# The gate product in fp32, in four strips of 32 queries, read from a whole fp32 copy of the turned x1

**Trace summary.** The page is one execution under the profiler, slowest core; times in us unless marked ns, Lnnn a source line. Parts: engine busy times, 40 slices in busy tenths (PEclk is TensorE's granted clock), DMA queues, the critical chain, the costliest instruction groups (busy, mean ns, idle before and its releaser), DMA issues.

```text
span 109.2 us, 2986 instructions; the slowest of 8 cores (107.4 to 109.2 us)
## 1 busy us (share of the span) xinstructions
PE 100.0 (92%) x1217; PEld 88.9 (81%) x1217; DVE 65.9 (60%) x189; ACT 50.9 (47%) x95; POOL 37.5 (34%) x71
## 2 busy tenths in 40 slices
PE   4999989849989899897999999999999999999990
PEld 3768647747769788696999999799999989899990
DVE  5667999069647979795523288847127816525211
ACT  4328075980877784728653323385522460142100
POOL 6127398476996747606200004500000450000000
PEclk9999999975999999999999999999999999999999
DMA  2999999303412042343100053441010001100011
GB/s 44 260 260 380 246 213 346 54 3 84 114 36 55 16 107 65 81 112 76 48 6 0 0 123 80 112 126 52 16 41 0 0 0 51 48 3 0 0 48 48
DMA packets 6799, 9.15 MB, mean 84 GB/s; under 512 B 1055, under 2 KB 5024, under 8 KB 6658
## 3 DMA queue, kind: packets, MB, share of 16 engines
q1 hardware_dynamic: 6786, 8.97, 31.2%
HBM read 4.91 MB, written 1.05 MB: 55 GB/s over the span
## 4 chain that ended last, share of the span: by engine, by line
PE 68%; SPq 11%; DVE 10%; issue 4%; ACT 3%; DMA 2%; ACTq 0%
SPq L256 11%; PE fb L852 6%; PE fb L853 6%; PE fb L854 5%; PE fb L879 5%; PE fb L619 5%; PE fb L881 5%; PE fb L880 5%; PE sc L778 4%; PE fb L861 3%; DVE nmr L1067 2%; PE sc L722 2%; DMA qs<-ql 2%; PE fb L691 2%; PE my L814 2%
## 5 line engine op out<-in xcount | busy, mean ns | idle before, releaser
L852 PE MATMUL fb<-x1h,wi 128*128 128x256 f32 x64 | 18.6, 291 | 0.0
L879 PE MATMUL fb<-wo,hh 128*128 128x256 f32 x64 | 18.6, 290 | 0.0
L1147 DVE SCALAR_TENSOR_TENSOR hl<-fb,hh 128x512 fp32r<-128x512 f32 x16 | 10.9, 684 | 12.4 <-ACT hh L557 12.4
L880 PE MATMUL fb<-wo,hh 128*128 128x256 f32 x64 | 17.9, 279 | 0.0
L881 PE MATMUL fb<-wo,hl 128*128 128x256 f32 x64 | 17.9, 279 | 0.0
L853 PE MATMUL fb<-x1l,wi 128*128 128x256 f32 x64 | 17.8, 278 | 0.0
L854 PE MATMUL fb<-x1h,wi 128*128 128x256 f32 x64 | 17.8, 278 | 0.0
L557 ACT ACTIVATE hh<-fb 128x512 fp32r<-128x512 f32 x16 | 9.6, 597 | 17.5 <-PE fb L861 17.5
L852 PEld LDWEIGHTS fb<-x1h,wi 128*128 128x128 f32 x64 | 12.1, 189 | 0.2
L853 PEld LDWEIGHTS fb<-x1l,wi 128*128 128x128 f32 x64 | 12.1, 189 | 0.0
L879 PEld LDWEIGHTS fb<-wo,hh 128*128 128x128 f32 x64 | 12.0, 188 | 0.0
(11 more groups left out here) (160 smaller groups left out, 237.2 us busy)
## 6 DMA issues: line engine op xcount, KB each, us to landing
xt<-x SPq DMA_DIRECT2D x4, 256.0 KB, 7.7
wi_raw<-wiT SPq DMA_DIRECT2D x2, 512.0 KB, 7.5
wo_raw<-woT SPq DMA_DIRECT2D x1, 1024.0 KB, 12.7
qs<-qh SPq DMA_DIRECT2D x16, 64.0 KB, 2.0
y<-x SPq DMA_DIRECT2D x8, 128.0 KB, 1.7
qm<-bT SPq DMA_DIRECT2D x4, 128.0 KB, 2.6
qm<-qh SPq DMA_DIRECT2D x4, 128.0 KB, 3.0
qs<-ql SPq DMA_DIRECT2D x8, 64.0 KB, 2.0
```

What stands on the lines that cost most here:

```text
L852: pe.matmul(out, wi[:, 0, k, c], x1h[:, f % 2, k, :], start=k == 0, stop=False)
L879: pe.matmul(o, hh[:, i, c], wo[:, i, 0, :], start=i == 0, stop=False)
L880: pe.matmul(o, hh[:, i, c], wo[:, i, 1, :], start=False, stop=False)
L1147: dve.scalar_tensor_tensor(hl[:, 2 * i:2 * i + 2, :], pairs_of(fb[i]), 0.0, hh[:, 2 * i:2 * i + 2, :].bitcast(F32), ALU.max, ALU.subtract) ...
```

**Starting point.**

| what | value |
|---|---|
| time, median of 3 runs | 110.66 us (109.83 to 110.87) |
| profiled execution, its own time | 111.17 us |
| span of its slowest core (core 5) | 109.2 us |
| spans of the 8 cores | 107.4 to 109.2 us |
| TensorE matmul busy | 100.0 us, 92% |
| TensorE weight load busy | 88.9 us, 81% |
| VectorE busy | 65.9 us, 60% |
| ScalarE busy | 50.9 us, 47% |
| GpSimd busy | 37.5 us, 34% |
| chain that ended last | PE 68%, DMA issue on SyncE 11%, DVE 10%, issue 4%, ACT 3% |

**Computes.**

```python
x = x + tanh(g_xattn) * attention(layernorm(x), ctx)      # 16 heads, 64 keys
h = layernorm(x)                                          # "x1n" in the kernel
logits = h @ gate_W.T + gate_b                            # 8 experts
top1   = argmax(softmax(logits))
base   = h @ wi_W.T + wi_b                                # 1024 hidden
for i in range(8):                                        # rank 4 each
    lora  = (h @ lora_A[i].T) @ lora_B[i].T
    out  += (top1 == i) * (relu(base + lora) @ wo_W.T + wo_b)
x = x + tanh(g_ffn) * out
```

**Change tried.** gA, the split weights of the gate, goes away with its two preparing instructions. ScalarE makes, beside x1h, a second copy x1f of the whole bank in fp32, and x1l, on VectorE, is made after it. The gate product takes x1f and the raw fp32 weights (40 columns instead of 80) in 16 strip matmuls of 32 queries each, in place of 8 matmuls of 128 queries; each strip writes its own 32 partitions. VectorE adds the bias in one instruction where it had two. The order of the calls on every engine stays.

```diff
@@ -100,7 +100,6 @@
         wi = sb("wi", [P, 2, KT, F], F32R)
         wo = sb("wo", [P, FT, 2, D], F32R)
         loraB = sb("loraB", [P, F], F32R)
-        gA = sb("gA", [P, KT, 2, GW], F32R)
         bT = sb("bT", [P, U * T], F32R)
 
 
@@ -128,6 +127,7 @@
         xt, x1 = sb("xt", [P, U, NT, D]), sb("x1", [P, U, NT, D])
         xn, x1n = sb("xn", [P, NT, D]), sb("x1n", [P, NT, D])
         xh, xl = sb("xh", [P, KT, T], F32R), sb("xl", [P, KT, T], F32R)
+        x1f = sb("x1f", [P, KT, T])
         x1h, x1l = sb("x1h", [P, 2, KT, T], F32R), sb("x1l", [P, 2, KT, T], F32R)
         qh, ql = sb("qh", [P, KT, T], F32R), sb("ql", [P, KT, T], F32R)
         qm = sb("qm", [P, U - PARTS, SIDES, KT, T], F32R)
@@ -148,7 +148,6 @@
 
 
         top, first = sb("top", [P, NT]), sb("first", [P, NT])
-        lg_hi = sb("lg_hi", [P, NT, GW])
         one_er = sb("one_er", [P, E, R])
         um, u3 = sb("um", [P, NT, ER]), sb("u3", [P, NT, TERMS, ER])
         uc = sb("uc", [P, NT, P], F32R)
@@ -161,9 +160,9 @@
         sc = [bank("sc0"), bank("sc1")]
         mx, my = bank("mx"), bank("my")
         v_ps = my[:, 0:D]
-        gate_ps = my[:, 0:NT * 2 * GW].rearrange("p (t a g) -> p t a g", t=NT, a=2)
-        lg = gate_ps[:, :, 0, :]
-        eqt = my[:, NT * 2 * GW:NT * (2 * GW + E)].rearrange("p (t e) -> p t e", t=NT)
+        gate_ps = my[:, 0:NT * GW].rearrange("p (t g) -> p t g", t=NT)
+        lg = my[:, NT * GW:2 * NT * GW].rearrange("p (t g) -> p t g", t=NT)
+        eqt = my[:, 2 * NT * GW:NT * (2 * GW + E)].rearrange("p (t e) -> p t e", t=NT)
         ucT_ps = my[:, T:2 * T]
         nmT_ps = [sc[0][:, 0:T]] * PARTS + [mx[0:H, 0:T]] * (U - PARTS)
 
@@ -183,7 +182,7 @@
             sem(n) for n in ("const_done", "clear_done", "ones_done", "ident_done", "one_hot"))
         both_one, both_done, vone_done = sem("both_one"), sem("both_done"), sem("vone_done")
         bT_hi, bT_done, km_one = sem("bT_hi"), sem("bT_done"), sem("km_one")
-        tanh_done, wob_done, gA_hi, gA_done = (sem(n) for n in ("tanh_done", "wob_done", "gA_hi", "gA_done"))
+        tanh_done, wob_done = (sem(n) for n in ("tanh_done", "wob_done"))
         wq_hi, wq_done, wi_hi, wi_done, wo_hi, wo_done = (sem(n) for n in ("wq_hi", "wq_done", "wi_hi", "wi_done", "wo_hi", "wo_done"))
         lb_hi, lb_done = sem("lb_hi"), sem("lb_done")
         warm_done, gb_done = sem("warm_done"), sem("gb_done")
@@ -207,8 +206,8 @@
         x1n_done = Events(sem("x1n_done"), NT)
 
 
-        x1T_full, x1h_done, x1l_done = (Events(sem(n)) for n in ("x1T_full", "x1h_done", "x1l_done"))
-        gate_full, gate_hi, gate_read = Events(sem("gate_full")), Events(sem("gate_hi")), Events(sem("gate_read"))
+        x1T_full, x1h_done, x1f_done, x1l_done = (Events(sem(n)) for n in ("x1T_full", "x1h_done", "x1f_done", "x1l_done"))
+        gate_full, gate_read = Events(sem("gate_full")), Events(sem("gate_read"))
         route = Events(sem("route"), NT + 2)
         u_hi, u_lo, um_done, uc_done = Events(sem("u_hi")), Events(sem("u_lo")), Events(sem("um_done"), NT), Events(sem("uc_done"))
         ucT_full, ucT_done = Events(sem("ucT_full")), Events(sem("ucT_done"))
@@ -344,10 +343,6 @@
                 for c in (slice(0, F // 2), slice(F // 2, F)):
                     pool.tensor_tensor(wi[:, 1, k, c], wi_raw[:, k, c], wi[:, 0, k, c].bitcast(F32), ALU.subtract).then_inc(wi_done, 1)
 
-            def gate_weight_low():
-                pool.wait_ge(gA_hi, 1)
-                pool.tensor_tensor(gA[:, :, 1, :], g_raw, gA[:, :, 0, :].bitcast(F32), ALU.subtract).then_inc(gA_done, 1)
-
             def lowrank_low():
                 pool.wait_ge(lb_hi, 1)
                 pool.tensor_tensor(loraB[0:LLOW, :], lb_raw[0:LLOW, :], loraB[0:LLOW, :].bitcast(F32), ALU.subtract).then_inc(lb_done, 1)
@@ -416,7 +411,6 @@
             wi_low(0)
             rstd_x(2)
             wi_low(1)
-            gate_weight_low()
             rstd_x1(0)
             keys_high(1)
             lowrank_low()
@@ -468,9 +462,8 @@
                 act.wait_ge(k_in, DMA)
                 act.activation(tg, tg, ACT.Tanh).then_inc(tanh_done, 1)
 
-            def gate_weight_high():
+            def gate_bias():
                 act.wait_ge(k_in, DMA)
-                act.activation(gA[:, :, 0, :], g_raw, ACT.Copy).then_inc(gA_hi, 1)
                 act.wait_ge(clear_done, 1)
                 act.activation(gb_b[:, 0:E], gb_c, ACT.Copy).then_inc(gb_done, 1)
 
@@ -546,6 +539,8 @@
             def split_x1(a):
                 x1T_full.wait(act, a)
                 act.activation(x1h[:, a % 2, :, :], pairs_of(my), ACT.Copy).then_inc(x1h_done.sem, 1)
+                gate_full.wait(act, a - 1)
+                act.activation(x1f[:, :, :], pairs_of(my), ACT.Copy).then_inc(x1f_done.sem, 1)
 
             def lowrank_rows(a):
                 ucT_full.wait(act, a)
@@ -572,7 +567,7 @@
             split_queries(1)
             wi_high(1)
             normalize_x(2)
-            gate_weight_high()
+            gate_bias()
             bias_high(1)
             split_x(2)
             lowrank_weight()
@@ -815,14 +810,13 @@
                 last.then_inc(x1T_full.sem, 1)
 
             def gate(a, t):
-                if a == 0:
-                    pe.wait_ge(gA_done, 1)
+                x1f_done.wait(pe, a)
                 x1l_done.wait(pe, a)
-                out = my[:, t * 2 * GW:(t + 1) * 2 * GW]
                 for k in range(KT):
-                    g = gA[:, k, :, :].rearrange("p a g -> p (a g)")
-                    pe.matmul(out, x1h[:, a % 2, k, t * P:(t + 1) * P], g, start=k == 0, stop=False)
-                    last = pe.matmul(out, x1l[:, a % 2, k, t * P:(t + 1) * P], g, start=False, stop=k == KT - 1)
+                    for q in range(PT):
+                        part = slice(q * PR, (q + 1) * PR)
+                        last = pe.matmul(my[part, t * GW:(t + 1) * GW], x1f[:, k, t * P + q * PR:t * P + (q + 1) * PR], g_raw[:, k, :],
+                                         start=k == 0, stop=k == KT - 1)
                 if t == NT - 1:
                     last.then_inc(gate_full.sem, 1)
 
@@ -1109,7 +1103,7 @@
                                           ).then_inc(v_done, 1)
 
             def split_x1(a):
-                x1h_done.wait(dve, a)
+                x1f_done.wait(dve, a)
                 dve.tensor_tensor(x1l[:, a % 2, :, :], pairs_of(my), x1h[:, a % 2, :, :].bitcast(F32), ALU.subtract).then_inc(x1l_done.sem, 1)
 
             def routing(a):
@@ -1119,9 +1113,7 @@
                     dve.wait_ge(ones_done, 3)
                 gate_full.wait(dve, a)
                 ucT_full.wait(dve, a - 1)
-                dve.tensor_tensor(lg_hi[:, :, :], lg, gb_b[:, :].unsqueeze(1).to_broadcast([P, NT, GW]), ALU.add).then_inc(gate_hi.sem, 1)
-                gate_hi.wait(dve, a)
-                dve.tensor_tensor(lg, gate_ps[:, :, 1, :], lg_hi[:, :, :], ALU.add).then_inc(gate_read.sem, 1)
+                dve.tensor_tensor(lg, gate_ps, gb_b[:, :].unsqueeze(1).to_broadcast([P, NT, GW]), ALU.add).then_inc(gate_read.sem, 1)
                 gate_read.wait(dve, a)
                 dve.tensor_reduce(top[:, :], lg[:, :, 0:E], AX_X, ALU.max).then_inc(route.sem, 1)
                 dve.tensor_copy(u3[:, :, 0:2, :].bitcast(F32R), lg[:, :, E:GW].unsqueeze(2).to_broadcast([P, NT, 2, ER])).then_inc(u_hi.sem, 1)
```

**Predicted.** TensorE was taken to set the time around the gate, with waits for x1l, uc and query DMAs. Units 0 to 3 gave +0.1, 0, +0.1 and about -0.1 us, summing to +0.1: 110.7 us, range 109.8 to 111.6.

**Outcome.** Run time went up by 2.7%.

The change made the kernel slower: 113.68 us (median of 4 runs, 112.83 to 113.75) against 110.77 us (4 runs, 109.83 to 111.61), ratio 1.0274 with a 95% interval of 1.0186 to 1.0361. The prediction was 110.7 us in a range of 109.8 to 111.6. The ratios are meant for runs outside the chip's slower state, in which the cores of a die run at a lower clock; as the loss found here lowers the clock of some cores itself, the medians of all runs are given beside them.

The account below looks back on a forecast made before the run.

Parts of the forecast that it names:

- Unit 1: the gate saves 0.5 us, and the wait for the query DMAs grows by the same amount: Unit 1's gate: x1l has slack, so 0.5 us is saved, but the 0.8 us query-DMA wait grows equally and returns it.
- Unit 0: +0.6 for the copy, -0.5 for the gate, +0.1 us, which the query DMAs inherit: Unit 0's gate, where TensorE already waits for x1l: net +0.1 us, passed to unit 2's queries and their DMA chain.
- The strips take 0.4 us, so a gate saves 0.5: Each unit's gate: 16 strips of 40 columns take about 0.4 us against 0.89, saving 2.0 us in four units.
- Unit 2: +0.1 us: Unit 2's gate: x1l ends just before it, so the copy's +0.6 and the gate's -0.5 again give +0.1 us.
- Unit 3: +0.6 - 0.5 - 0.25, about -0.1 us: Unit 3's path through x1l, gate and routing to uc: copy +0.6, gate -0.5, one VectorE addition fewer -0.25 us.
- No change from the preparation of the gate weights: The gate weights' preparation: it lies in idle time, so removing it gives nothing.
- The strongest slower way, strips at half the rate, 112.2 us: Gates: strips at half the attention values' rate save nothing; units 0, 2, 3 pay 0.6 + 0.6 + 0.35 us. Slower by over 1%: 0.21.

**Why the prediction was wrong.**

**The main cause of the slowdown, which no term of the prediction held, is a load of TensorE's code that moved onto the last query DMA.** The kernel went from 110.77 to 113.68 us. The fp32 strips are 64 matmul and weight-load records a unit where the old gate had 16. By the end of unit 1's gate that is 96 records more, and the code load, one packet of 16 KB, that used to come at 54 to 56 us now comes at 49 to 51 us. There the last transfer of unit 2's low queries (their low halves, ql) is under way. From its issue to its landing this took 3.18 us instead of 2.00 on the slowest core, and TensorE waited up to 2.7 us at the scores of unit 2 instead of up to 1.4. On four of the eight cores the granted clock then fell to the lower level for 3.4 us, which made the stretch from these scores to turn_lowrank of unit 1 5.4 us long instead of 3.85. The slowest core sets the time, so it counts what both did together: 2.7 of that core's 3.0 us.

Three runs show it. The changed kernel with 48 more strips ahead of turn_lowrank of unit 0, which put the load elsewhere, took 112.19 us against 114.41 for the changed kernel itself on that chip. The kernel before with 24 extra strips at that place, and nothing else of the change, took 1.6% longer by its ratio, though its four runs are spread from 0.3 to 3.1 us above; with the same strips after the DMAs it took 0.15% longer, within its interval.

The traces also show how the load does it. Its packet sits on one of the 16 DMA engines that carry the transfer, and the landing counts all 16. On one core of the changed kernel the load ran from 0.91 to 1.97 us after the issue: 60 of the 64 data packets had started by 1.7 us, the other four started only from 1.97 us on, and 15 of the 16 semaphore increments came by 2.02 us, the last at 2.95. So the data themselves waited behind the load. Its last 4-byte packet started at 2.24 us, 0.7 us before the increment, where in the kernel before it is 0.3 us. The Trainium skill ("DMA: Bandwidth & Descriptors", Queues, rings and completion order) says that a DMA's semaphore write lands only after every earlier write of that DMA engine, across its queues. That would fit these further 0.4 us; no run here isolates it.

What is not shown is why the clock fell on some cores and not on others after waits of the same length.

Step by step:

- *Unit 1: the gate saves 0.5 us, and the wait for the query DMAs grows by the same amount.* This is the step that failed. It took the landing for fixed. The landing itself moved, by 0 to 1.9 us from core to core, though its bytes and its place in the order were the same; only the count of TensorE's instructions had changed. On the two cores where the load came too late to touch the transfer, the step held: the stretch from the first low-query DMA to the scores was 3.95 us, as before.
- *Unit 0: +0.6 for the copy, -0.5 for the gate, +0.1 us, which the query DMAs inherit.* The two terms held: +0.49 and -0.40 us in the mean of the cores. The inheritance did not: from the first turn of x1 to the first low-query DMA it was 17.38 us instead of 17.57, as the later steps gave more back than the gate lost. With the copy alone in the kernel before, turn_lowrank of unit 0 came no later after the turn of x1 (6.4 us in both).
- *The strips take 0.4 us, so a gate saves 0.5.* Slightly mis-sized: a gate took 0.43 to 0.49 us where the old one had 0.81 to 0.91, so it saves 0.4 us. The strips were priced at the rate of the attention values, 64 records in 0.77 us.
- *Unit 2: +0.1 us.* It was +0.4: the gate came 0.73 us later after turn_lowrank of unit 1, and 0.32 us came back behind it. Of the 0.4 us, 0.2 arose around the gate, where the copy cost 0.5 and the shorter gate gave back 0.4, and 0.2 ahead of the turn of x1, where the change alters no call.
- *Unit 3: +0.6 - 0.5 - 0.25, about -0.1 us.* Held: +0.62 and -0.71 us.
- *No change from the preparation of the gate weights.* Nothing in the traces contradicts it.
- *The strongest slower way, strips at half the rate, 112.2 us.* It did not happen, and the loss was larger than it. The mechanism on the slow side was another one.

A second term was missing too, and it is small. With the changed kernel each output or hidden matmul of 256 columns is followed by the next after 119.0 ns, with the kernel before after 116.9 ns (means from turn_lowrank of unit 1 to the end, 297 such steps a core). Over 297 steps that is 0.6 us. All four traces of the changed kernel, with and without extra strips, have 119.0, and all four of the kernel before, with extra strips or with the copy, have 116.9, so neither the copy nor the count of instructions makes it. Which part of the rest does, the fp32 gate or the place of the tiles in memory, stays open. It accounts for the 0.2 us ahead of the turn of x1 in unit 2, and for the growth of the last stretch, from turn_lowrank of unit 3 to the end (13.28 against 13.13 us in the mean, where the slower steps alone add 0.22).

The compute path alone, from the scores to the end when neither the landing nor the clock interferes, is +0.6 us (56.06 against 55.48 us in the mean of the cores, the changed kernel with 48 early strips against the kernel before). The prediction had summed it to about nothing for units 2 and 3, and copy, gates and routing do nearly cancel there; the slower steps are what is left. By these 0.6 us alone the time would be about 111.4 us, inside the range, but the changed kernel with 48 early strips was 0.8 us over the kernel before by the medians and 1.3 us by the ratio, which is at the range's upper end or past it.

**What to carry to other kernels.**

Adding or taking TensorE instructions moved the later code loads here, and each holds one DMA engine for about 1 to 2 us. Before costing such a change, look in the DMA view where the loads lie and which late, critical transfers they could meet. After it, compare landing times of equal DMAs core by core: 1 us more of waiting there was followed on some cores by a fall of the clock that cost 1.5 us on top. When a difference is larger than the traced instructions explain, pad the instruction stream at a place where the engine waits anyway. That moves the loads and changes little else, and a control pad after the suspect tells the two apart.

**What the runs showed of the hardware.**

- A code load of TensorE is one packet of 16 KB on one DMA engine and took 0.9 to 2.0 us. In the four traces in which it met the last low-query transfer (64 KB), it delayed the landing on all 20 cores on which it started 0.3 to 1.4 us after the transfer's issue, on 2 of the 8 on which it started 1.4 to 1.7 us after it, and on none of the 4 on which it started later. What waits is the share of the data that goes through the same DMA engine.
- The load in question comes by count. It started after 1191 to 1201 of TensorE's records in the kernel before, 1219 to 1222 in the changed kernel, 1215 to 1227 and 1218 to 1239 in those with 24 and 48 early strips, 1267 to 1285 with 16. In time the 24 strips moved it from 55 to about 49.5 us, 16 more on top of the change only about 1 us further, and 48 more past a whole earlier stretch, to 41 to 43 us. In between, TensorE stands waiting. That its sequencer reads ahead during the wait would fit, but was not tested.
- The fall of the clock is not a fixed consequence of the wait. In the two profiled executions of the changed kernel it followed on 8 of the 12 cores that had waited 1.7 us or more, and on none of those that had waited 0.4 us or less. In the kernel before with 24 early strips, waits of 1.6 to 1.9 us brought none in the profiled execution. Each fall lasted 3.41 us, and one core in five of the eight traces has another at 23 to 24 us, in the kernel before too.
